# A graph layer and a mixture of experts: how many experts' weights are fetched and rounded before the first block

**Profiler page.** The page is one execution under the profiler, slowest core; times in us unless marked ns, Lnnn a source line. Parts: engine busy times, 40 slices in busy tenths (PEclk is TensorE's granted clock), DMA queues, the critical chain, the costliest instruction groups (busy, mean ns, idle before and its releaser), DMA issues.

```text
span 594.6 us, 13942 instructions
## 1 busy us (share of the span) xinstructions
PE 532.9 (90%) x4764; PEld 395.6 (67%) x4765; DVE 454.0 (76%) x971; ACT 281.2 (47%) x540; POOL 278.3 (47%) x242
## 2 busy tenths in 40 slices
PE   5899898999899997999999999981799999999970
PEld 3798788566466664666666656571578888878860
DVE  4989999773689999899899443189998767677672
ACT  2776677242443353324522410264376566565561
POOL 7563223030083324324532452342577777777753
PEclk9999999898989998999999999995899999999995
DMA  8437200300131433133321213589598888888875
GB/s 247 153 82 192 96 1 6 79 1 1 46 97 70 142 106 107 69 108 125 118 93 53 89 53 104 106 313 311 154 317 158 164 153 163 151 154 156 146 106 71
DMA packets 40360, 72.26 MB, mean 122 GB/s; under 512 B 12571, under 2 KB 16801, under 8 KB 39633
## 3 DMA queue, kind: packets, MB, share of 16 engines
q0 software_dynamic: 11840, 26.06, 23.6%
q1 hardware_dynamic: 21779, 32.36, 17.9%
q10 hardware_dynamic: 6680, 13.06, 6.7%
HBM read 43.97 MB, written 29.06 MB: 123 GB/s over the span
## 4 chain that ended last, share of the span: by engine, by line
PE 67%; DVE 19%; ACT 4%; issue 4%; DMA 3%; POOL 1%; DVEq 0%; SPq 0%; PEldq 0%; ACTq 0%; POOLq 0%
PE psum L1587 24%; PE psum L1742 10%; PE psum L1732 9%; PE psum L1626 8%; PE psum L1571 5%; PE psum L1501 5%; DVE hot_lo L1177 4%; PE psum L1710 3%; DVE hot_key L1177 3%; DMA bound_rows<-in_dst,chunk_i 2%; DMA dst_i<-in_dst 1%; DVE stat L981 1%; PE psum L1478 1%; ACT h L784 1%; DVE he_hi L1424 1%
## 5 line engine op out<-in xcount | busy, mean ns | idle before, releaser
L757 ACT ACTIVATE counts<-psum 128x400 bf16<-128x400 f32 x125 | 61.6, 508 | 132.6 <-PE psum L1571 131.2
L1587 PE MATMUL psum<-counts,z_hi 125*128 125x500 bf16 x400 | 105.0, 384 | 2.8 <-ACT h L784 1.9
L1177 DVE TENSOR_TENSOR hot_key<-iota_key,key_w 128x800 f16<-128x800 f16 x125 | 80.6, 645 | 30.9 <-PE psum L1571 30.3
L1587 PE MATMUL psum<-counts,z_lo 125*128 125x500 bf16 x400 | 103.5, 382 | 0.0
L1177 DVE TENSOR_TENSOR hot_lo<-iota_lo,lo_w 128x1024 f16<-128x1024 f16 x125 | 102.4, 819 | 0.0
L696 POOL DMA_INDIRECT out_x<-y,target_i x47 | 75.0, 1596 | 32.3 <-issue 17.8
L1571 PEld LDWEIGHTS psum<-hot_key,hot_lo 128*128 128x128 f16 x1000 | 56.2, 98 | 26.6 <-issue 5.4
L1587 PEld LDWEIGHTS psum<-counts,z_lo 125*128 125x128 f16 x400 | 39.8, 100 | 47.6 <-issue 4.2
L938 ACT ACTIVATE he<-psum,eb_col,up_undo 128x128 f32<-128x128 f32 x94 | 42.7, 458 | 58.5 <-PE psum L1732 56.9
L658 POOL TENSOR_TENSOR xt<-xt_whole,xt 125x512 f16<-125x512 f32 x20 | 44.6, 2228 | 54.1 <-DVE xt L1217 42.5
L1571 PE MATMUL psum<-hot_key,hot_lo 128*128 128x100 f16 x1000 | 64.4, 209 | 5.5 <-DVE hot_lo L1177 2.9
(11 more groups left out here) (278 smaller groups left out, 1124.1 us busy)
## 6 DMA issues: line engine op xcount, KB each, us to landing
out_x<-x SPq DMA_DIRECT2D x20, 224.0 KB
xt_d<-xt SPq DMA_DIRECT2D x20, 224.0 KB
x_res<-in_x SPq DMA_DIRECT2D x19, 224.0 KB
up_raw<-in_L_ffn_W ACTq DMA_DIRECT2D x8, 512.0 KB, 4.0
up_d<-up_split ACTq DMA_DIRECT2D x8, 512.0 KB
w_both<-up_d SPq DMA_DIRECT2D x8, 512.0 KB, 7.1
w_raw<-in_L_ffn_W SPq DMA_DIRECT2D x8, 512.0 KB, 9.0
W_raw<-in_L_gnn_W ACTq DMA_DIRECT2D x2, 1024.0 KB, 5.6
```

What stands on the lines that cost most here:

```text
L757: act.activation(counts[:, it % 2, :, place:place + W], psum[:, WIN + w % 2, 0:MW].rearrange("p (w h) -> p h w", w=W), ACT.Copy).then_inc( ...
L1177: ins = dve.tensor_tensor(hot[:, w % RING].rearrange("p s (n two) -> p s n two", two=2), iota[:].rearrange("p (o n two) -> p o n two", o=1 ...
L1587: ins = mm(psum[:, AGG + c, 0:GN], half[:, t, c * 128:(c + 1) * 128], counts[0:P, g % 2, t], start=(t == 0 and n == 0), stop=(t == T - 1 a ...
```

**Old kernel.**

| what | value |
|---|---|
| time, median of 3 | 596.91 us (592.46 to 597.79) |
| the profiled execution: its own time | 596.31 us |
| its span | 594.6 us |
| PE busy | 532.9 us (90%) |
| DVE busy | 454.0 us (76%) |
| ACT busy | 281.2 us (47%) |
| POOL busy | 278.3 us (47%) |
| chain that ended last, by engine | PE 67%, DVE 19%, ACT 4%, issue 4%, DMA 3% |
| read from DRAM, written | 43.97 MB, 29.06 MB |

**Computes.**

```python
eps = 0.0
agg = jax.ops.segment_sum(x[src], dst, num_segments=N_NODES)
h = (1.0 + eps) * x + agg
h = jax.nn.relu(h @ W1 + b1)
out = h @ W2 + b2
...
gate = jax.nn.softmax(xt @ Wg, axis=-1)
topv, topi = jax.lax.top_k(gate, K)
topv = topv / (jnp.sum(topv, axis=-1, keepdims=True) + 1e-06)
scores = jnp.zeros((T, E), dtype=xt.dtype).at[jnp.arange(T)[:, None], topi].set(topv)
out = jnp.zeros_like(xt)
for e in range(E):
    h = jax.nn.gelu(xt @ W1[e] + b1[e], approximate=False)
    ye = h @ W2[e] + b2[e]
    out = out + ye * scores[:, e:e + 1]
...
x = x + _L0_gnn_ref(_layernorm(x, axis=-1), edge_index, L0_gnn_W1, L0_gnn_b1, L0_gnn_W2, L0_gnn_b2)
x = x + _L0_ffn_ref(_layernorm(x, axis=-1)[None], L0_ffn_Wg, L0_ffn_W1, L0_ffn_b1, L0_ffn_W2, L0_ffn_b2)[0]
```

**Change tried.** AHEAD goes from 4 to 2 and LOADED from 5 to 3. So the weights of experts 0 and 1 are fetched when the last sums are done, those of expert 2 behind the last stores, and those of experts 3 to 7 once blocks 0 and 1 have been gathered (before: 0 to 3, then 4, then 5 to 7 once blocks 0 to 3 had been). ACT rounds the weights of experts 2 and 3 no longer between the last group's rows, but in blocks 0 and 1; those of experts 4 to 7 stay in blocks 2 to 5. What DVE and PE do, and its order, stays.

```diff
-AHEAD = 4
-LOADED = 5
+AHEAD = 2
+LOADED = 3
...
             norm2(G - 1, 1)
             norm2(G - 1, 2)
             std2(G - 1, 3)
-            split_high(2)
             norm2(G - 1, 3)
 
-            split_high(3)
             act.wait_ge(S["slots_known"], SHARES)
             act.activation(shifted[:], shifted[:], ACT.Exp, scale=2.0 ** -UP)
```

**After the run.** The edit cost 0.75% of the run time.

| | median | from, to | runs |
|---|---|---|---|
| before | 592.04 us | 588.84, 597.79 | 39 |
| changed | 597.00 us | 593.10, 603.32 | 39 |

The ratio is 1.0075, with a 95% interval of 1.0056 to 1.0095: about 4.4 us slower on 592.04 us. The quotient of the two medians is 1.0084; the ratio leaves out the two slow runs of the changed kernel, of 602.34 and 603.32 us. The forecast of 599.5 us stood on three runs of before whose median was 596.91 us; as a difference it was 2.6 us.

A forecast was written before the change was run, and what follows sets the result against it. DVE's routing work, then PE, were taken to set the pace, with late weights holding ACT and so PE. Terms 0.4 + 2.5 - 0.4 gave about 2.5 us slower: 599.5 us, range 595.0 to 604.5 us.

The forecast's parts named there:

- What bounds the first blocks: First blocks: DVE's routing work, then PE set the pace; PE busy 9.93 of 10 us, DVE 9.65, DMA engines full.
- The two roundings taken out ahead of the blocks: Ahead of the blocks, on ACT: two roundings of 1.04 us beside DVE's chain; 0 us won, 1 us at most.
- 0.4 us booked as won at the start: At the start: "a little won", entered in the sum as minus 0.4 us.
- The two roundings put into blocks 0 and 1: Blocks 0 and 1, on ACT: the same two roundings cost 0.4 us, since ACT has slack there.
- The landing of five experts: First blocks: 5.2 MB land from about 424 us; 31 us by the rate before, 26 us with DMA engines full throughout.
- The price of that landing: First blocks: weights land 2 to 3 us late, ACT's in-order waits hold the next Gelu and PE; 2.5 us in the sum.
- The rate of before: Weight transfers in the first blocks: 3.1 MB in 18.6 us, so five experts land at 455 us, 7 us late.
- The two shorter terms: In the sum: plus 0.4 us for roundings in blocks 0 and 1, minus 0.4 us won at the start.
- The strongest way to the other side: First blocks: stalls free DMA engines, experts land in time; routing comes 1 us forward; 595.5 us, no chance of its own.
- The time itself: Whole kernel: 599.5 us; faster by over 1% 0.05, within 1% 0.73, slower by over 1% 0.22.
- 3 us of head start: Weight fetches at blocks 0 and 1: five experts land from about 424 us on, 3 us earlier than the fetches before.

**Why the prediction was right in kind and too small.**

The main cause: the weights of experts 3 to 7 (5.2 MB) now have to land during the first blocks, where before it were those of experts 5 to 7 (3.1 MB). The DMA engines are full there, the last of the weights landed at 447.2 us of the trace, and ScalarE, which works in the order of its program, waited 5.8 us for them ahead of its roundings. The next block's Gelu stood behind each wait, so TensorE idled 5.5 us ahead of the second matmul, against 1.3 us before. Measured was a ratio of 1.0075 (1.0056 to 1.0095), 4.4 us; the blocks took 172.2 us in place of 167.8 us. With the same fetches and the roundings two blocks apart, the waits were gone and the kernel took 593.46 us, ratio 1.0019 (0.9987 to 1.005).

Point by point, as the prediction put it:

- What bounds the first blocks. It said that TensorE and VectorE are nearly always busy and that ScalarE's waits pass on to them. That held: VectorE idled 1.93 us for a Gelu behind a wait of 2.43 us.
- The two roundings taken out ahead of the blocks: 0 us won there, and 0.4 us booked as won at the start. The first was right, the second not: two kernels that fetch and round there as the changed one does had 43.2 us from the first weight fetch to the first Gelu, as before.
- The two roundings put into blocks 0 and 1: 0.4 us. The trace shows nothing of it: with the fetches as before and these roundings moved, the blocks took 167.7 us, against 167.8 us. The kernel took 592.38 us, ratio 0.9993 (0.9962 to 1.0023), which can't tell 0.4 us from nothing.
- The landing of five experts: 31 us from the first issue by before's rate, 26 us by an estimate that leaned on full DMA engines. The sum took the 26 us. Measured were 28.9 us.
- The price of that landing: 2.5 us. This is the step that was mis-sized; it was 4.4 us, as the landing took 2.9 us longer than the 26 us, from a start 3.7 us ahead of the first Gelu where 2.8 us were assumed. The rate of before, 3.1 MB in 18.6 us or 169 GB/s for the weights, gave a last expert at 455 us (7.8 us behind the rounding of before, not 7). At 5.2 MB in 28.9 us the weights got 181 GB/s, close to before's rate. The two shorter terms cancelled, as booked, and did no harm to the sum.
- The strongest way to the other side, that stalled blocks leave the DMA engines to the weights. The windows show it in part: GpSimd's adds and gathers run on while ScalarE waits, at a DMA share of 1.07 and 305 GB/s, and only at the end does the share fall to 0.96. It was not enough: in the kernel whose roundings wait for nothing the last weights landed 25.5 us behind the first Gelu, and with the stalls 25.2 us, so the stalls gave the weights next to nothing.
- The time itself. 599.5 us was said from a before of 596.91 us in three runs; over 39 runs before has 592.04 us. The predicted time came out 2.5 us above the measured 597.00 us, although the loss was 1.8 us greater than forecast: the base was 4.9 us high. So it is in part luck that it came out this near: the two errors have opposite signs.

What the sum left out is that a start of the fetches 3 or 4 us earlier is worth next to nothing. The prediction gave the five experts 3 us of head start. With the fetches held back until four blocks were gathered instead of two, they took 25.0 us in place of 28.9 us, the last rounding began 25.7 us behind the first Gelu in place of 25.3 us, and the kernel took 596.39 us, ratio 1.0074 (1.0037 to 1.0112).

And the other place for the weights has a price as well. With three experts fetched behind the last stores, none of the roundings waited, and the blocks took 167.7 us, but the rows of block 0 came late (6.0 us from issue to landing, against 4.1 us), the first Gelu came 2.2 us later, and the kernel took 595.65 us, ratio 1.0066 (1.0038 to 1.0095). Where the rest of these 3.9 us lies is open. Before, four experts are fetched at the sums' end, and in the traces that costs nothing: from the first of these fetches to the first Gelu the kernel took 43.2 us with four experts fetched there and 43.2 us with two.

**What to carry to other kernels.**

Fetch what is needed early in a stretch in which nothing waits for a transfer, even if the engines are full there too; the same bytes cost up to 4.4 us where an in-order engine waits for them. When a transfer's landing is in doubt, look at who waits for it and what stands behind that wait: here the rounding was needed only when its expert's first block came, blocks later, and moving it away from the landing won back most of the loss (3.0 of 4.4 us in the traces) with no byte moved. In full DMA engines estimate a landing by the bytes and the rate measured there, not by when it is issued; and take a time's base from enough runs, as three of them stood 4.9 us off.

**What the runs showed of the hardware.**

A transfer of 0.5 MB took between 4.6 and 20.6 us to land in one kernel, by what was in flight with it. Weights and gathers share the DMA engines: for the first gathers, from 408 to 428 us, the median from issue to landing was 4.0 us before and 7.7 us after.

```profile
DMA to landing us min/median/max: 3.5/4.0/8.6
```

```profile
DMA to landing us min/median/max: 3.4/7.7/9.5
```

The Trainium skill says in "DMA: Bandwidth & Descriptors", section "Queues, rings and completion order", that each DMA engine goes round between the queues it has work for, one packet at a time; gathers in GpSimd's queue that slow down beside SyncE's weights agree with that, though no run here shows single packets. Slower gathers were not what cost the changed kernel its time, as they are issued eight blocks ahead: with one expert rounded in every second block and the same fetches their median was 9.2 us, and that kernel was the fastest of the three that fetch five experts there. TensorE's granted clock stood at 0.72 in one stretch of 6 us of the profiled execution after, while all 6 us of it count as busy, and the same stage ran at before's pace in two other kernels with the same fetches; one profile of a stage is not enough to charge its 2.0 us to a change.
